# Graph attention block: rounded copies moved from ScalarE and VectorE to GpSimd, and the last graph's inverse roots from GpSimd to ScalarE and VectorE

## The diff under test

GpSimd makes the rounded copies of x for graphs 2 and 3 (`xt_hi`), of w_out (`wout_hi`, two halves) and of w1 and w2 (`w12_hi`); before, ScalarE made those of x and w_out and VectorE that of w1 and w2. For the last graph (g = 3) the inverse roots of both layer norms are made by ScalarE's square root with the epsilon as bias (`std1`, `std2`, after one small activation that loads the function's table) and VectorE's reciprocal (`inv_std1`, `inv_std2`); for the other graphs they stay with GpSimd's add and power. The order of steps is new on four engines, and the table of banks is new. Among the moves on GpSimd, `w12_lo`, `residual` and `bias_rows` stand earlier. Which engine rounds which head's ELU output is written in another form and stays the same (head 1 by VectorE).

The diff, cut to its core:

```diff
-    ('a', 0): 0, ('a', 1): 1, ('wh', 0, 0): 4, ('a', 2): 3, ('a', 3): 5, ('wh', 0, 1): 2, ('wh', 0, 2): 0,
...
+    ('a', 0): 0, ('a', 1): 1, ('wh', 0, 0): 5, ('a', 2): 2, ('a', 3): 3, ('wh', 0, 1): 4, ('wh', 0, 2): 7,
...
     LN_BY_POOL = 0
-    HI_ON_DVE = (1,)
+    SQRT_FROM = 3
+    HI_ON_DVE = ((0, 1), (1, 1), (2, 1), (3, 1))
+    HI_ON_POOL = ()
...
         def hi_out(g, h):
 
+            def maker(at):
+                return h_hi_dve if at in HI_ON_DVE else h_hi_pool if at in HI_ON_POOL else h_hi_done
             before = [(a, b) for a in range(G) for b in range(H) if (a, b) <= (g, h)]
-            on_dve = sum(b in HI_ON_DVE for _, b in before)
-            return (h_hi_dve, on_dve) if h in HI_ON_DVE else (h_hi_done, len(before) - on_dve)
+            return maker((g, h)), sum(maker(at) is maker((g, h)) for at in before)
...
+        def rstd1_out(g, c):
+
+            n = norm_step(g, c)[0]
+            return (rs1_done, n) if g < SQRT_FROM else (rs1_dve, n - SQRT_FROM)
+
+        def rstd2_out(g, c):
+            n = norm_step(g, c)[0]
+            return (rs2_done, n) if g < SQRT_FROM else (rs2_dve, n - SQRT_FROM)
...
 
-                pool.wait_ge(xt_hi_done, g + 1)
+                pool.wait_ge(*((xt_hi_done, g + 1) if g < 2 else (xt_hi_pool, g - 1)))
                 nc.gpsimd.tensor_tensor(flat(xt[1][:, g % 2, :, :]), x_buf[:, g, :], flat(xt[0][:, g % 2, :, :]),
                                         ALU.subtract).then_inc(xt_lo_pool, 1)
+
+            def xt_hi(g):
+
+                pool.wait_ge(xt_loaded[g], 16)
+                pool.wait_ge(proj_ready, 4 * (g - 1))
+                pool.wait_ge(f_ready, g - 1)
+                nc.gpsimd.tensor_copy(flat(xt[0][:, g % 2, :, :]), x_buf[:, g, :]).then_inc(xt_hi_pool, 1)
 
...
+            def wout_hi(j):
+
+                pool.wait_ge(wo_loaded, 16)
+                k = slice(j * KC // 2, (j + 1) * KC // 2)
+                nc.gpsimd.tensor_copy(wo[0][:, k, 0:O], raw_wo[:, k, :]).then_inc(wo_hi_done, 1)
...
+            def w12_hi():
+
+                pool.wait_ge(w12_loaded, 16)
+                nc.gpsimd.tensor_copy(w12s[0][:, :, :, :].rearrange("p w c o -> p (w c o)"),
+                                      raw_w12).then_inc(w12_hi_done, 1)
 
...
-            wheads_lo(1), wheads_lo(2), wheads_lo(3), xt_lo(1), xt_lo(2), bias_rows(0), norm(0, 0), norm(0, 1)
-            norm(0, 2), norm(0, 3), xt_lo(3), wout_lo(0), wout_lo(1), norm(1, 0), norm(1, 1), wout_lo(2), wout_lo(3)
-            h_lo(0, 0), h_lo(0, 1), h_lo(0, 2), norm(1, 2), u2_lo(), h_lo(0, 3), norm(1, 3), norm(2, 0), h_lo(1, 0)
-            h_lo(1, 1), norm(2, 1), norm(2, 2), norm(2, 3), h_lo(1, 2), h_lo(1, 3), bias_rows(1), h_lo(2, 0)
-            h_lo(2, 1), norm(3, 0), h_lo(2, 2), bias_rows(2), norm2(0), norm(3, 1), h_lo(2, 3), norm(3, 2)
-            norm(3, 3), w12_lo(0), w12_lo(1), h_lo(3, 0), norm2(1), h_lo(3, 1), h_lo(3, 2), norm2(2), o_lo(0)
-            out_res(0), residual(0), o_lo(1), residual(1), rstd1(0, 0), out_res(1), out_res(2), o_lo(2), rstd1(1, 0)
-            residual(2), rstd2(0, 0), rstd2(1, 0), rstd1(2, 0), residual(3), rstd1(3, 0), rstd1(3, 1), rstd2(2, 0)
-            rstd2(3, 0), rstd2(3, 1)
+            wheads_lo(1), wheads_lo(2), wheads_lo(3), xt_lo(1), xt_hi(2), xt_lo(2), wout_hi(0), bias_rows(0)
+            wout_lo(0), w12_hi(), norm(0, 0), norm(0, 1), norm(0, 2), w12_lo(0), wout_hi(1), xt_hi(3), norm(0, 3)
+            bias_rows(1), xt_lo(3), wout_lo(1), norm(1, 0), norm(1, 1), h_lo(0, 0), h_lo(0, 1), h_lo(0, 2)
+            w12_lo(1), u2_lo(), wout_lo(2), wout_lo(3), norm(1, 2), h_lo(0, 3), norm(1, 3), norm(2, 0), h_lo(1, 0)
+            h_lo(1, 1), norm(2, 1), norm(2, 2), residual(0), residual(1), norm(2, 3), h_lo(1, 2), h_lo(1, 3)
+            norm(3, 0), h_lo(2, 0), h_lo(2, 1), norm2(0), h_lo(2, 2), norm(3, 1), h_lo(2, 3), norm(3, 2), norm(3, 3)
+            h_lo(3, 0), bias_rows(2), norm2(1), residual(2), h_lo(3, 1), h_lo(3, 2), norm2(2), o_lo(0), out_res(0)
+            out_res(1), o_lo(1), residual(3), rstd1(0, 0), out_res(2), o_lo(2), rstd1(1, 0), rstd2(0, 0)
+            rstd2(1, 0), rstd1(2, 0), rstd2(2, 0)
...
-            a_rows(0), a_rows(1), project_a(1, 0), project_b(1, 0), a_rows(2), project_a(0, 0), a_rows(3)
-            project_b(0, 0), project_a(0, 1), project_a(3, 0), project_a(2, 0), project(0, 0), project_a(1, 1)
...
+            a_rows(0), a_rows(1), a_rows(2), a_rows(3), project_a(1, 0), project_a(0, 0), project_a(0, 1)
+            project_b(0, 0), project_a(1, 1), project_a(3, 0), project_a(2, 0), project_a(3, 1), project(0, 0)
+            a_rows(4), project_b(1, 0), project(0, 1), project_b(2, 0), project_a(2, 1), project(0, 2)
+            project_b(3, 0), f_rows(0), project(0, 3), f_rows(1), f_turned(0), f2_spread(0, 0), f2_spread(0, 1)
...
-            def wout_hi(j):
-                act.wait_ge(wo_loaded, 16)
-                k = slice(j * KC // 2, (j + 1) * KC // 2)
-                copy(wo[0][:, k, 0:O], raw_wo[:, k, :]).then_inc(wo_hi_done, 1)
-
             def xt_hi(g):
                 act.wait_ge(xt_loaded[g], 16)
-                if g >= 2:
-                    act.wait_ge(proj_ready, 4 * (g - 1))
-                    act.wait_ge(f_ready, g - 1)
                 copy(flat(xt[0][:, g % 2, :, :]), x_buf[:, g, :]).then_inc(xt_hi_done, 1)
 
...
+            def sqrt_table():
+
+                nc.scalar.activation(table_load[:, :], ones_r[:, 0:1].bitcast(F32), ACT.Sqrt)
+
+            def std1(g, c):
+                n, at = norm_step(g, c)
+                act.wait_ge(mv1_done, NC * g + (c + 1 if g == G - 1 else NC))
+                nc.scalar.activation(sd1[:, g, at], mv1[:, g, at, 1], ACT.Sqrt, bias=eps_c[:, 0:1]).then_inc(sd1_done, 1)
+
+            def std2(g, c):
+                n, at = norm_step(g, c)
+                act.wait_ge(mv2_done, NC * g + (c + 1 if g == G - 1 else NC))
+                nc.scalar.activation(sd2[:, g, at], mv2[:, g, at, 1], ACT.Sqrt, bias=eps_c[:, 0:1]).then_inc(sd2_done, 1)
+
...
-            g_hi(3), out_res(3), norm_out(0, 0), norm_out(0, 1), norm_out(1, 0), norm_out(1, 1), norm_out(2, 0)
-            norm_out(2, 1), norm_out(3, 0)
...
+            g_hi(2), out_res(3), g_hi(3), norm_out(0, 0), norm_out(0, 1), norm_out(1, 0), norm_out(1, 1)
+            sqrt_table(), std1(3, 0), std1(3, 1), norm_out(2, 0), std2(3, 0), norm_out(2, 1), std2(3, 1)
+            norm_out(3, 0)
...
-            def w12_hi():
-                dve.wait_ge(w12_loaded, 16)
-                nc.vector.tensor_copy(w12s[0][:, :, :, :].rearrange("p w c o -> p (w c o)"),
-                                      raw_w12).then_inc(w12_hi_done, 1)
-
...
-                dve.wait_ge(rs1_done, norm_step(g, c)[0])
+                dve.wait_ge(*rstd1_out(g, c))
...
+            def inv_std1(g, c):
+
+                n, at = norm_step(g, c)
+                dve.wait_ge(sd1_done, n - SQRT_FROM)
+                nc.vector.reciprocal(rs1[:, g, at], sd1[:, g, at]).then_inc(rs1_dve, 1)
+
+            def inv_std2(g, c):
+                n, at = norm_step(g, c)
+                dve.wait_ge(sd2_done, n - SQRT_FROM)
+                nc.vector.reciprocal(rs2[:, g, at], sd2[:, g, at]).then_inc(rs2_dve, 1)
+
...
-                dve.wait_ge(rs2_done, norm_step(g, c)[0])
+                dve.wait_ge(*rstd2_out(g, c))
...
+            add_res(1, 1), stats2(1, 0), stats2(1, 1), aggr2(1, 0), shift(0, 0), aggr2(1, 1), g_lo(3), stats1(2, 0)
+            stats1(2, 1), aggr1(2, 0), shift(1, 0), aggr1(2, 1), scale1(2, 0), stats1(3, 0), scale1(2, 1)
+            aggr1(3, 0), add_res(2, 0), stats1(3, 1), add_res(2, 1), stats2(2, 0), stats2(2, 1), scale1(3, 0)
+            aggr1(3, 1), inv_std1(3, 0), aggr2(2, 0), aggr2(2, 1), add_res(3, 0), scale1(3, 1), stats2(3, 0)
+            inv_std1(3, 1), shift(2, 0), aggr2(3, 0), add_res(3, 1), stats2(3, 1), inv_std2(3, 0), aggr2(3, 1)
+            shift(3, 0), inv_std2(3, 1), norm_out(3, 1)
```

More of the change, by code:

```diff
@@ L134, in gat_block @@
         rs2 = sb("rs2", [P, G, NC], F32)
+        sd1 = sb("sd1", [P, G, NC], F32)
+        sd2 = sb("sd2", [P, G, NC], F32)
         shift2 = sb("shift2", [P, G, NC], F32)
@@ L166, in gat_block @@
         dve_chain, pool_chain = sem("dve_chain"), sem("pool_chain")
+        xt_hi_pool = sem("xt_hi_pool")
         xt_hi_done, xt_lo_dve, xt_lo_pool = sem("xt_hi_done"), sem("xt_lo_dve"), sem("xt_lo_pool")
@@ L176, in gat_block @@
         po_done = [sem(f"po{mc}_done") for mc in range(NC)]
-        h_hi_dve, last_o_res = sem("h_hi_dve"), sem("last_o_res")
+        h_hi_dve, h_hi_pool, last_o_res = sem("h_hi_dve"), sem("h_hi_pool"), sem("last_o_res")
         v_hi_done, fc2_done, v_lo_done = (sem(f"{s}") for s in ("v_hi_done", "fc2_done", "v_lo_done"))
@@ L187, in gat_block @@
             sem(f"{s}") for s in ("bn1_done", "mv1_done", "ve1_done", "rs1_done", "scaled"))
+        sd1_done, sd2_done, rs1_dve, rs2_dve = (sem(f"{s}") for s in ("sd1_done", "sd2_done", "rs1_dve", "rs2_dve"))
```

(114 more changed lines are left out.)

13 lines of the change are left out of this document (9 added, 4 removed), and 29 rows, old and new, of the table BANK.

## What the kernel has to compute

```python
def gat_heads(x, adj, W, a):               # multi-head dense graph attention
    Wh = einsum('bnf,hfo->bhno', x, W)     # "projection"
    f1 = einsum('bhno,ho->bhn', Wh, a[:, :O])
    f2 = einsum('bhno,ho->bhn', Wh, a[:, O:])
    e = leaky_relu(f1[..., None] + f2[:, :, None, :], 0.01)
    e = where(adj > 0, e, -1e9)
    return einsum('bhnm,bhmo->bhno', softmax(e), Wh)

# x [32, 256, 256], 4 heads, all widths 256
h = elu(gat_heads(x, adj, W_heads, a_heads))            # to [32, 256, 1024]
out = elu(gat_heads(h, adj, W_out[None], a_out[None])[:, 0])
y = relu(out @ w1 + b1) @ w2 + b2 + out
y = (y - mean(y)) / sqrt(var(y) + 1e-5) * ln_gamma + ln_beta
x = x + y
return (x - mean(x)) / sqrt(var(x) + 1e-5)
```

## Baseline

| | |
|---|---|
| time, two runs | 124.4 and 125.68 us, median 125.04 |
| the profiled execution's own time | 124.05 us |
| its span, as the page gives it (the cores' spans: 120.8 to 122.1) | 121.0 us |
| TensorE busy | 109.6 us (91%), 804 matmuls |
| ScalarE busy | 101.4 us (84%) |
| VectorE busy | 95.5 us (79%) |
| GpSimd busy | 78.9 us (65%) |
| mean granted TensorE clock, cores | 0.971 to 0.980 |
| waits of TensorE that the profile lists | 1.7, 1.3 and 0.5 us, all before 16 us |
| last steps of the last graph, from the last matmuls | from about 113 us to 119.6 us |

### Its profile

One profiled execution on the slowest core, in us unless ns is written; L12 is line 12 of the kernel. 1 busy time (PEld: TensorE's weight loads), 2 busy tenths in 40 slices (PEclk: granted clock), 3 DMA queues, 4 the chain that ended last, 5 costly groups with the idle time before them and its releaser, 6 DMA issues. The chain is left out here.

```text
span 121.0 us, 2597 instructions; the slowest of 8 cores (120.8 to 122.1 us)
## 1 busy us (share of the span) xinstructions
PE 109.6 (91%) x804; PEld 103.1 (85%) x804; DVE 95.5 (79%) x313; ACT 101.4 (84%) x262; POOL 78.9 (65%) x94
## 2 busy tenths in 40 slices
...
DMA packets 3513, 6.47 MB, mean 53 GB/s; under 512 B 406, under 2 KB 1452, under 8 KB 3372
## 3 DMA queue, kind: packets, MB, share of 16 engines
...
## 5 line engine op out<-in xcount | busy, mean ns | idle before, releaser
L364 POOL TENSOR_TENSOR att<-att,inv 128x512 f32<-128x512 f32 x16 | 16.6, 1040 | 19.5 <-DVE inv L1051 19.5
L379 POOL TENSOR_TENSOR ht_lo<-elu_w,ht_hi 128x512 fp32r<-128x512 f32 x15 | 19.2, 1291 | 4.1 <-ACT ht_hi L678 3.8
L572 PE MATMUL bank<-wo_hi,ht_hi 128*128 128x258 f32 x64 | 18.7, 292 | 0.0
L461 PE MATMUL bank<-pt_hi,proj_hi 128*128 128x256 f32 x64 | 18.5, 289 | 0.0
L572 PE MATMUL bank<-wo_lo,ht_hi 128*128 128x258 f32 x64 | 18.1, 283 | 0.0
L461 PE MATMUL bank<-pt_lo,proj_hi 128*128 128x256 f32 x64 | 18.1, 282 | 0.0
L572 PE MATMUL bank<-wo_hi,ht_lo 128*128 128x258 f32 x64 | 18.1, 282 | 0.0
L461 PE MATMUL bank<-pt_hi,proj_lo 128*128 128x256 f32 x64 | 18.0, 282 | 0.0
L751 ACT ACTIVATE att<-att,negmax 128x256 f32<-128x256 f32 x32 | 17.3, 591 | 0.0
L1043 DVE CUSTOM_DVE_ANT_0 att<-bank,mask 128x256 f32<-128x256 f32 x32 | 12.1, 420 | 3.2 <-ACT bank L741 3.2
L741 ACT ACTIVATE bank<-bank,f1c 128x256 f32<-128x256 f32 x32 | 13.5, 528 | 0.1
...
## 6 DMA issues: line engine op xcount, KB each, us to landing
...
```

Source lines behind the costliest of these rows:

```text
L364: nc.gpsimd.tensor_tensor(att[:, s, :, :], att[:, s, :, :], inv[:, s, :].unsqueeze(2).broadcast_to([P, NC, N]), ALU.mult).then_inc(probs_d ...
L379: nc.gpsimd.tensor_tensor(flat(ht[1][:, s, :, :]), elu_w[:, (i - 1) % ELU_SLOTS, :], flat(ht[0][:, s, :, :]), ALU.subtract).then_inc(h_lo_ ...
L461: mm = nc.tensor.matmul(ps, lhs(a, i), rhs(b, i), start=(start and i == 0 and j == 0), stop=(last_stop and i == n - 1 and j == 2))
L572: mm = nc.tensor.matmul(ps[:, 0:OX], ht[s][:, slot, oc, mc * P:(mc + 1) * P], wo[t][:, k, :], start=(k == 0 and j == 0), stop=(k == KC - 1 ...
```

## Expected

The prediction took ScalarE and TensorE together to bound the kernel from 20 to 80 us, and VectorE's list and one chain to bound the end. Sum: 125.04 - 1.3 - 0.3 - 0.2 = 123.2 us, range 121.2 to 125.3.

## Timing with the edit

Change in run time: +8.1%.

The changed kernel took 134.75 us (median of 13 runs, 134.42 to 135.72) against 124.71 us for the kernel before (10 runs, 124.28 to 125.68): slower, ratio 1.0814, 95% interval 1.0761 to 1.0866. One further run took 123.96 us. The number is that of a granted clock, the share of full speed at which the chip lets TensorE run: in each of the 13 runs two to six cores showed a mean granted clock of 0.81 to 0.82 and spans of 132.2 to 133.5 us. The other cores ended about as early as before, all but five of them by 121.2 us (the five at 122.1 to 124.4). These runs are not set aside here, since this kernel hardly runs in another way.

The account below looks back on a forecast made before the run.

Parts of the forecast that it names:

- TensorE as saturated from 20 us on: 20 to 80 us: almost no gap on TensorE; about 1.5 us to save before 50 us, nothing from 60 us on.
- The slower case that was named: First graph: GpSimd's early copies delay normalizations, TensorE gets holes of about 3 us at 24 to 32 us: 126.5 us; slower 0.07.
- GpSimd's added work: GpSimd gets five copies, at most 10 us added, where it was busy 3.1 of the 10 us from 20.
- The gain from a relieved ScalarE: ScalarE sheds some 3 us of copies; at most TensorE's idle 1.5 us comes off the end, counted as 1.3.
- The tail: End of kernel: ScalarE's root and a reciprocal replace GpSimd's power; four reciprocals join VectorE's list; net 0.3 us gained.
- The load of the function table: Tail: the table load for the root falls into a ScalarE gap of 3.8 us before 117.63 us.
- The new orders: New orders of steps and new banks: 0.2 us gained, called uncertain.

## Afterwards

### Why the prediction was wrong

**The main cause.** The changed kernel is slower since its opening, the order of the first 15 us on TensorE, ScalarE and VectorE, makes it likely that the granted TensorE clock of one or more pairs of cores falls to 0.81 of full at about 11 us and stays there. A core hit takes 132 to 134 us, most of the others 120.2 to 121.2 us, and the time is that of the slowest. On one chip the changed kernel took 134 us or more in 5 of 6 runs (median 134.60 us); with the old opening on those three engines in 0 of 6 (123.00 us); with its own opening and one idle stretch of 1.49 us in TensorE near 9 us in 1 of 12 (125.58 us); the kernel before in 0 of 17 (124.84 us). Two edits, one of which only adds a wait, took the loss away. That the opening does it is shown on this one chip, with few runs of each kernel; the change as a whole lost its clock in 13 of 14 runs of the result too, where the kernel before did in 0 of 10.

**The step that failed: the clock was left out of the sum.** The prediction reckoned only in durations and waits, all read at a granted clock of 1.00, and took that clock for given. It read TensorE as saturated from 20 us on, which was right, and that is just the state in which a lower clock costs in full: 152 matmuls instead of 171 between 60 and 80 us. The range (121.2 to 125.3 us) had no room for a fall of the clock. The slower case that was named, GpSimd's new copies delaying the first normalizations and leaving TensorE holes between 24 and 32 us (126.5 us), did not come: on a core with full clock TensorE was busy for all of 20 to 40 us, and the kernel with the old opening has the same copies and lists behind it and is faster than before.

**GpSimd's added work, forecast at most 10 us: within that bound, and harmless.** The rounding copies took 1.05, 1.05, 1.03, 0.62 and 0.61 us, 4.4 us in all, since a copy of 1024 columns takes less than a subtraction of 512 (1.18 us).

**The gain from a relieved ScalarE, forecast at 1.3 us: mis-sized.** ScalarE did get gaps (9.39 us busy of the 10 from 20 us, before 10.00). But on a core with full clock the time from the first projection of graph 1 to the last matmul was 95.84 us before (15.62 to 111.46), 95.66 us after (15.92 to 111.58) and 95.66 us with the old opening (15.50 to 111.16). So 0.18 us came of it, in one traced core of each kernel, where counts of matmuls had given an estimate of 1.5 us to be saved.

**The tail, forecast at 0.3 us: right in kind, too small.** From the start of the last matmul to VectorE's last step it was 6.46 us before and 5.80 us after, 0.66 us less. The wait for the last root went from 0.72 to 0.32 us, and VectorE's reciprocals took 0.13 to 0.16 us each and not in a row on the path. The load of the function table was forecast to fall into a gap of ScalarE. It took 1.28 us, from 111.76 us, and the root behind it was done 0.68 us before VectorE used it (113.44 and 114.12 us), so it delayed nothing. The Trainium skill's page "ScalarE activation tables: per-element evaluation and per-set limits" (section "What a function is on this engine") gives 1283 ns for such a load, and the trace agrees.

**The new orders, entered as 0.2 us gained without a working: the opening lost time even at full clock.** Graph 1's first projection started at 15.92 us, before at 15.62 us; TensorE had begun the score rows 0.38 us later, waiting for VectorE. With the old opening put back it started at 15.50 us.

**What the change is worth at full clock.** In its two runs in which no core lost its clock the changed kernel took 123.96 and 124.07 us, against medians of 124.71 and 124.84 us of the kernel before beside it: some 0.8 us less, not the 1.8 us of the forecast. One core shows where it comes from: 0.3 us lost in the opening, 0.18 us gained in the middle and 0.66 us in the tail, 0.5 us in all. With the old opening put back it took 123.00 us. That this is near the forecast of 123.2 us is luck, as it is another kernel and the terms were off. The slowest core's span fell by 1.1 us there (120.5 to 121.1 us in the six runs, median 120.65, against 121.5 to 122.9, median 121.7), and the time by 1.8 us. The rest is not in the spans and not explained.

**What stays open.** Which part of the opening decides, and why. ScalarE's and VectorE's orders were never put back without TensorE's on a chip where the changed kernel lost its clock for good, and the whole old opening was run on one chip only. On a second chip, with only TensorE's old list back, 4 of 5 runs still took 133.7 us or more, the full change 4 of 4, and the kernel before 3 of 7. On a third chip the edits of TensorE's list alone, of VectorE's first two steps alone and of the pause all stayed near 124 to 126 us, but the changed kernel was not run there. The low clock came on that chip too: on cores 4 to 7 it fell to 0.81 at 12 to 13 us, with TensorE's old list as well as with its new one in the kernel before, and was back by 30 us. So the opening may decide less whether the clock falls than whether it comes back; no run tells the two apart.

A gap-free stream by itself is not enough. The kernel with the old opening has nearly the same stream of matmuls from 5.5 to 12.6 us as the changed one, 0.4 us earlier, and TensorE is busy for all of 6 to 12 us on 7 of its 8 cores, against 5 of 8 for the changed one. That the cause behind it is a limit on current or power is an argument and was not measured. TensorE and VectorE are busy all the time and the DMA queues at their densest when the clock falls, 344 to 418 GB/s between 10 and 12 us on three traced cores of the changed kernel. But one of the three (356 and 389 GB/s) kept its clock, and the kernel before moves 287 to 422 GB/s on three of its cores there and has VectorE full as well. The Trainium skill's page "TensorE: Matmul & The Clock Gate" (Part 1, under "Seeing it yourself") names such a limiter: a peak-current limit that holds TensorE at 13/16 of its clock while dense matmuls run on several cores of a die, and it says that the whole die is taken down. The level agrees with the rows (0.81). The whole die does so only in part: all four cores of one die fell in 5 of the 13 runs of the changed kernel near 134.75 us; in the other 8 never more than one pair of a die fell, and the two others of that die kept 0.97 to 0.99. Nor did it always hold while the load lasted, as the cores that came back by 30 us show.
